# Expert outputs by way of nine DRAM planes, added to the shared output in SBUF

**Trace summary.** One profiled execution on the slowest core, in us unless ns is written; L12 is line 12 of the kernel. 1 busy time (PEld: TensorE's weight loads), 2 busy tenths in 40 slices (PEclk: granted clock), 3 DMA queues, 4 the chain that ended last, 5 costly groups with the idle time before them and its releaser, 6 DMA issues. The chain is left out here.

```text
span 425.7 us, 6851 instructions
## 1 busy us (share of the span) xinstructions
PE 308.6 (73%) x1811; PEld 213.8 (50%) x1811; DVE 255.1 (60%) x828; ACT 165.0 (39%) x396; POOL 265.5 (62%) x282
## 2 busy tenths in 40 slices
PE   3979999873778888369997889696996788890000
PEld 1967888863445544236665556254572455460000
DVE  4844898887798888727775546264463455230094
ACT  2735877752433434124442333232332223210065
POOL 4436565567133332274887878877788888666475
PEclk9998999985699999759999989699798999696555
DMA  8500133222321010143555445555355434322474
GB/s 236 190 26 27 51 111 111 81 82 74 63 25 50 26 50 25 32 131 88 138 162 120 76 88 110 120 116 122 47 110 120 115 69 67 32 26 25 93 202 124
DMA packets 50348, 37.91 MB, mean 89 GB/s; under 512 B 12112, under 2 KB 44880, under 8 KB 50320
## 3 DMA queue, kind: packets, MB, share of 16 engines
q1 hardware_dynamic: 38688, 27.79, 21.7%
q0 software_dynamic: 11264, 8.92, 15.1%
q10 hardware_dynamic: 368, 0.86, 0.7%
HBM read 22.62 MB, written 10.75 MB: 78 GB/s over the span
## 5 line engine op out<-in xcount | busy, mean ns | idle before, releaser
L584 POOL DMA_INDIRECT ffn_sum<-eo,idx_out x64 | 101.1, 1580 | 26.5 <-issue 18.3
L562 POOL DMA_INDIRECT xg<-token_table,idx_in x64 | 68.8, 1074 | 30.9 <-issue 18.3
L1069 ACT ACTIVATE gelu<-bank 128x512 f32<-128x512 f32 x64 | 38.2, 597 | 91.9 <-PE bank L870 89.8
L1456 DVE TENSOR_TENSOR hid<-gelu,bank 128x512 f32<-128x512 f32 x64 | 44.0, 688 | 38.0 <-PE bank L870 37.2
L895 PEld LDWEIGHTS bank<-w_down,hid 128*128 128x128 f32 x512 | 58.9, 192 | 4.6 <-issue 3.7
L895 PE MATMUL bank<-w_down,hid 128*128 128x128 f32 x512 | 60.0, 275 | 0.9 <-issue 0.9
L868 PE MATMUL bank<-xgT_hi,w_gu_hi 128*128 128x512 f16 x128 | 54.6, 426 | 1.5 <-DVE xgT_lo L1421 1.5
L869 PE MATMUL bank<-xgT_lo,w_gu_hi 128*128 128x512 f16 x128 | 54.8, 428 | 0.0
L870 PE MATMUL bank<-xgT_hi,w_gu_lo 128*128 128x512 f16 x128 | 53.9, 421 | 0.0
L546 POOL TENSOR_TENSOR shid<-sgelu,sup 128x512 f32<-128x512 f32 x16 | 20.7, 1294 | 43.7 <-ACT sup L1038 43.7
L1421 DVE TENSOR_TENSOR xgT_lo<-bank,xgT_hi 128x512 f16<-128x512 f32 x16 | 11.1, 692 | 40.8 <-ACT xgT_hi L1060 40.8
(11 more groups left out here) (229 smaller groups left out, 651.6 us busy)
## 6 DMA issues: line engine op xcount, KB each, us to landing
w_gu<-in_w_experts SPq DMA_DIRECT2D x16, 512.0 KB, 4.2
w_down<-in_w_experts SPq DMA_DIRECT2D x16, 256.0 KB, 2.7
x_sb<-in_x SPq DMA_DIRECT2D x8, 256.0 KB, 5.1
xT_now<-xT SPq DMA_DIRECT2D x16, 128.0 KB, 2.0
token_table<-xr SPq DMA_DIRECT2D x16, 128.0 KB, 1.9
xT<-xrT SPq DMA_DIRECT2D x16, 128.0 KB, 2.0
ffn_sum<-sout SPq DMA_DIRECT2D x8, 256.0 KB, 2.3
xT<-ffn_sum SPq DMA_DIRECT2D x8, 256.0 KB, 3.7
```

The costliest lines, as they stand in the source:

```text
L562: nc.gpsimd.indirect_dma_start(out=xg[:, k, t, :], out_offset=None, in_=table[:, :], in_offset=bass.IndirectOffsetOnAxis(ap=idx_in[:, k4, ...
L584: nc.gpsimd.indirect_dma_start(out=acc[:, :], out_offset=bass.IndirectOffsetOnAxis(ap=idx_out[:, k4, t:t + 1], axis=0), in_=eo[:, k, t, :] ...
L1069: nc.scalar.activation(gelu[:, c % 2, :], bank[2 + c % 2][:, :], ACT.Gelu, scale=1.0 / W_UP).then_inc(gelu_done, 1)
L1456: nc.vector.tensor_tensor(hid[:, kk % 2, c, :], gelu[:, c % 2, :], bank[4 + c % 2][:, :], ALU.mult).then_inc(hid_done, 1)
```

**Timings so far.**

| | us |
|---|---|
| median of 3 runs | 428.46 (428.13 to 428.79) |
| the profiled execution's span | 425.7 |
| GpSimd (POOL) busy | 265.5 (62%) |
| TensorE (PE) busy | 308.6 (73%) |
| VectorE (DVE) busy | 255.1 (60%) |
| ScalarE (ACT) busy | 165.0 (39%) |
| GpSimd busy in each stretch of 20 us from 230 to 370 | 15.9 to 16.7 |
| ACT, DVE, POOL busy from 410 to 426 | 9.87, 9.53, 9.63 |
| DMA rate from 400 to 410 | 219 GB/s |

**Reference program.**

```python
scores = softmax(flat_x @ gate_w.T).T
topk_weight, topk_idx = top_k(scores, C)          # C = 512 tokens for each of 16 experts
xg = flat_x[topk_idx]
h = gelu(einsum('ecd,eid->eci', xg, Wg)) * einsum('ecd,eid->eci', xg, Wu)
eo = einsum('eci,edi->ecd', h, Wd) * topk_weight[..., None]
flat_out = zeros_like(flat_x).at[topk_idx.reshape(-1)].add(eo.reshape(-1, d))
shared = gelu(x @ Sg.T) * (x @ Su.T) @ Sd.T
x = x + layernorm(flat_out + shared)
```

**Patch.** Each of `ffn_plane0` to `ffn_plane8` is a DRAM tensor of 4096 x 128 floats (2 MB). All are zeroed by DMAs issued from ScalarE's queue before the attention loop. Experts 0 to 13 share planes 0 to 6 in pairs; experts 14 and 15 have one each. The first expert of a plane writes its rows (bypass), the second adds to them. Planes 0 to 7 are loaded whole and added by VectorE to the shared output, which stays in SBUF (`hsum`, in the memory of `xn`). At the end TensorE copies `hsum` into eight PSUM banks by a product with the identity and accumulates plane 8 on it; the last stage reads PSUM in chunks of 4, 8, 8, 8 and 4 tiles. `place` is the token number with its bits rearranged, so that a plane is read with 16 KB in a row for each partition. There are four buffers for gathered tokens and four for `eo` instead of two, and gathers run four experts ahead. All expert loops are unrolled. In the last stage the mean and the variance come from six operations for a whole chunk instead of one `bn_aggr` for each tile.

```diff
-    acc = nc.dram_tensor("ffn_sum", [TOK, D], F32, kind="Internal").ap()
+    NPL = E // 2 + 1
+    planes = [nc.dram_tensor(f"ffn_plane{m}", [TOK, D], F32, kind="Internal").ap() for m in range(NPL)]
+
+    def plane_of(n):
+        return n // 2 if n < E - 2 else NPL - E + n
+
+    def opens(n):
+        return n == 0 or plane_of(n) != plane_of(n - 1)
+
+    def closing(m):
+        return 2 * m + 1 if m < E // 2 - 1 else E - NPL + m
...
+        hsum = xn[:, :, :, :].rearrange("p g i d -> p (g i d)")[:, 0:TOK].rearrange("p (t d) -> p t d", d=D)
+        arrived = [xT[:, :].rearrange("p (t d) -> p t d", d=D),
+                   early[:, :, :].rearrange("p c n -> p (c n)").rearrange("p (t d) -> p t d", d=D)]
...
+            def load_plane(m):
+
+                n, k = closing(m), m % 2
+                sp.wait_ge(scattered[n % OB], 16 * NS * (n // OB + 1))
+                need(sp, plane_added, 4 * (m - 1))
+                sp.dma_start(arrived[k], planes_v[m]).then_inc(plane_loaded[k], 16)
+
+            for e in range(2, E + 1):
+                if e < E:
+                    sp.wait_ge(gu_hi_ready, e - 1)
+                    sp.wait_ge(gu_lo_ready, e - 1)
+                    sp.dma_start(w_gu[:, e % 2, :], w_experts[e, :, 0:GU]).then_inc(gu_loaded[e % 2], 16)
+                if e > 2:
+                    sp.wait_ge(eo_done, e - 2)
+                    sp.dma_start(w_down[:, (e - 1) % 2, :], w_experts[e - 1, :, GU:]).then_inc(down_loaded[(e - 1) % 2], 16)
+
+                if e >= 6 and e % 2 == 0:
+                    load_plane(e // 2 - 3)
+            for m in range(E // 2 - 2, NPL - 1):
+                load_plane(m)
+
+            sp.wait_ge(scattered[(E - 1) % OB], 16 * NS * (E // OB))
+            sp.wait_ge(plane_added, 4 * (NPL - 2))
+            for i, (lo, hi) in enumerate(LAST_LOADS):
+                sp.dma_start(arrived[0][:, lo:hi, :], planes_v[NPL - 1][:, lo:hi, :]).then_inc(sum_loaded[i], 16)
...
+            def gather(n):
+                k = n % XB
                 pool.wait_ge(idx_step, PER_IDX * (n + 1))
-                need(pool, xg_turned, n - 1)
-                need(pool, kept, n - 1)
-
+                if n >= XB:
+                    pool.wait_ge(xg_turned, n - XB + 1)
+                    pool.wait_ge(kept, n - XB + 1)
                 pool.sem_inc(pool_waited, 1)
                 for t in range(NS):
                     nc.gpsimd.indirect_dma_start(
                         out=xg[:, k, t, :], out_offset=None, in_=table[:, :],
-                        in_offset=bass.IndirectOffsetOnAxis(ap=idx_in[:, k4, t:t + 1], axis=0)).then_inc(gathered[k], 16)
-
-            def scatter(s):
-                n, h, k4 = s
-                k, pair = k4 % 2, 2 * h + k4 // 2
-
-                for g in range(2):
-                    pool.wait_ge(sh_stored[g], 16 * (NG // 2))
-                tail = isinstance(n, int) and n == E - 1
-                if not tail:
-                    pool.wait_ge(eo_scaled, 2 * (n + 1))
-
-                if k == 0:
-                    need(pool, scattered[1], 16 * NS * pair)
-                else:
-                    pool.wait_ge(scattered[0], 16 * NS * (pair + 1))
+                        in_offset=bass.IndirectOffsetOnAxis(ap=idx[:, n, t:t + 1], axis=0)).then_inc(gathered[k], 16)
+
+            def scatter(n):
+                k = n % OB
+
+                if n == 0:
+                    pool.wait_ge(zeroed, 16 * NPL)
+                if n % PLACES == 0:
+                    pool.wait_ge(places_ready, n // PLACES + 1)
+                if not opens(n):
+                    pool.wait_ge(scattered[(n - 1) % OB], 16 * NS * ((n - 1) // OB + 1))
+                if n < E - 1:
+                    pool.wait_ge(eo_scaled, n + 1)
                 pool.sem_inc(pool_waited, 1)
                 for t in range(NS):
-                    if tail:
-                        pool.wait_ge(tail_scaled, t + 2)
+                    if n == E - 1:
+                        pool.wait_ge(tail_scaled, t + 1)
                     nc.gpsimd.indirect_dma_start(
-                        out=acc[:, :], out_offset=bass.IndirectOffsetOnAxis(ap=idx_out[:, k4, t:t + 1], axis=0),
-                        in_=eo[:, k, t, :], in_offset=None, compute_op=ALU.add).then_inc(scattered[k], 16)
-
-            def experts(h, k):
-                if s := stage(h, k, -2, E, E_TURN):
-                    gather(s)
-                if s := stage(h, k, 1, E, E_TURN):
-                    scatter(s)
+                        out=planes[plane_of(n)][:, :],
+                        out_offset=bass.IndirectOffsetOnAxis(ap=place[:, n, t:t + 1], axis=0),
+                        in_=eo[:, k, t, :], in_offset=None,
+                        compute_op=ALU.bypass if opens(n) else ALU.add).then_inc(scattered[k], 16)
...
+            for n in range(AHEAD):
+                gather(n)
+            for n in range(E):
+                if n + AHEAD < E:
+                    gather(n + AHEAD)
+                scatter(n)
...
+            pe.wait_ge(eo_scaled, E - 1)
+            pe.wait_ge(tail_scaled, NS)
+            for b in range(8):
+                if b % 2 == 0:
+                    pe.wait_ge(plane_added, 4 * (NPL - 2) + b // 2 + 1)
+                nc.tensor.matmul(bank[b][:, :], ident[:, :], hsum[:, 4 * b:4 * b + 4, :], start=True, stop=False)
+            for i, (lo, hi) in enumerate(LAST_LOADS):
+                pe.wait_ge(sum_loaded[i], 16)
+                for b in range(lo // 4, hi // 4):
+                    nc.tensor.matmul(bank[b][:, :], ident[:, :], arrived[0][:, 4 * b:4 * b + 4, :],
+                                     start=False, stop=True).then_inc(summed, 1)
...
+            act.wait_ge(zeros_set, 1)
+            for m in range(NPL):
+                act.dma_start(planes[m].rearrange("(q r) d -> q (r d)", q=P).rearrange("q (b n) -> q b n", n=1024),
+                              zeros.unsqueeze(1).to_broadcast([P, 4, 1024])).then_inc(zeroed, 16)
...
+            for n, (lo, hi) in enumerate(LAST):
+                act.wait_ge(fin_shift, n + 1)
+                for i in range(lo, hi):
+                    nc.scalar.activation(hsum[:, i, :], bank[i // 4][:, i % 4 * D:i % 4 * D + D], ACT.Identity,
+                                         bias=fin_less[:, i:i + 1], scale=fin_rstd[:, i:i + 1]).then_inc(fin_normed, 1)
...
+            def add_plane(m, seg):
+
+                t = slice(8 * seg, 8 * seg + 8)
+                dve.wait_ge(plane_loaded[m % 2], 16 * (m // 2 + 1))
+                if m >= 1:
+                    dve.wait_ge(plane_added, 4 * (m - 1) + seg + 1)
+                nc.vector.tensor_tensor(hsum[:, t, :], hsum[:, t, :], arrived[m % 2][:, t, :],
+                                        ALU.add).then_inc(plane_added, 1)
...
+            def scale_out(n):
+                k = n % OB
+
+                if n >= OB:
+                    dve.wait_ge(scattered[k], 16 * NS * (n // OB))
...
+            for n in range(E + 1):
+                later = n + AHEAD + 1
+                m = (n - 5) // 2
+                if n < E:
+                    hidden(n, 0)
+                if later < E:
                     start_slots(later)
+                if n + 1 < E:
+                    weights_lo(n + 1)
+                if n >= 1:
+                    scale_out(n - 1)
+                if n < E:
+                    hidden(n, 1)
+                if n + 1 < E:
+                    tokens_lo(n + 1)
+                    keep_scores(n + 1)
+                if n < E:
+                    hidden(n, 2)
+                if m >= 0:
+                    add_plane(m, 2 * ((n - 5) % 2))
+                if n < E:
+                    hidden(n, 3)
+                if later < E:
                     index(later)
+                    if later % PLACES == PLACES - 1:
+                        places(later // PLACES)
+                if m >= 0:
+                    add_plane(m, 2 * ((n - 5) % 2) + 1)
+            for m in range((E - 5) // 2 + 1, NPL - 1):
+                for seg in range(4):
+                    add_plane(m, seg)
...
+            def last_stats(lo, hi):
+                for i in range(lo, hi):
+                    if i % 4 == 0:
+                        dve.wait_ge(summed, i // 4 + 1)
+                    nc.vector.bn_stats(fin_stat[:, i, :], bank[i // 4][:, i % 4 * D:i % 4 * D + D]).then_inc(fin_step, 1)
```

More of the change, by code:

```diff
@@ L162, in build @@
         rstd2 = sb("rstd2", [P, 2, 4])
+        fin_stat = sb("fin_stat", [P, NT, 6])
+        fin_sums = sb("fin_sums", [P, NT, 2])
+        fin_gap = sb("fin_gap", [P, NT])
+        fin_gap2 = sb("fin_gap2", [P, NT])
+        fin_within = sb("fin_within", [P, NT])
+        fin_veps = sb("fin_veps", [P, NT])
+        fin_rstd = sb("fin_rstd", [P, NT])
+        fin_less = sb("fin_less", [P, NT])
         xr = sb("xr", [P, 2, 2, D])
@@ L290, in build @@
         sh_out_copied = sem("sh_out_copied")
-        sh_stored = [sem(f"sh_stored{i}") for i in range(2)]
+        zeros_set = sem("zeros_set")
```

(266 more changed lines are left out.)

202 lines of the change are left out of this document (43 added, 159 removed).

**Predicted.** The prediction took GpSimd to set the pace from the first scatter to the last landing. Its terms summed as 428.5 - 21 (earlier last landing) + 11 (longer end) + 2 (zeroing) = about 420 us, 80% range 403 to 433.

**Outcome.** The kernel now needs 5.8% more time.

The changed kernel takes 451.99 us (median, 450.25 to 454.28) against 428.62 us of the kernel before timed beside it. The ratio is 1.0576, with a 95% interval of 1.0532 to 1.062. The profiled executions have spans of 448.5 and 425.7 us, a difference of 22.8 us.

A forecast was written before the change was run, and what follows sets the result against it.

The forecast's parts named there:

- The zeroing of 19 MB during attention may delay its small copies by 0 to 6 us; I take 2.: Attention stage: zeroing the planes may delay attention's small copies by 0 to 6 us, taken as 2 us.
- The last landing 21 us earlier: Expert loop on GpSimd: cheaper writing scatters and fewer last waits bring the last landing to 379 us, about 21 us earlier.
- the two prices that the prediction weighed: GpSimd, 36 writing scatters: between a gather's price (49 us) and an adding scatter's (68 us), leaning to the lower.
- The end 11 us longer: After the last landing: plane loads, adds, products, statistics, ACT's tiles and a store take about 36 us, 11 more than before.
- Unrolling and the dropped index copies bring nothing: Expert loops: unrolling and dropped index copies lie off GpSimd's path and bring nothing.
- The prediction's own road to a slower kernel: Near 437 us if writing scatters cost like adding ones and DMA traffic stretches attention and landings; chance of slower 0.21.

**Why the prediction was wrong.**

The forecast was faster, near 420 us (403 to 433); the kernel takes 452 us, 5.8% more than before. The main cause is the zeroing of the nine planes by ScalarE ahead of the attention loop. Put into the kernel before alone, it costs 27.8 us (454.83 against 426.99). With the same nine DMAs issued later by the sync engine, while the ranks of the tokens are searched, the changed kernel takes 426.64 us, the same as before within its interval (a ratio of 0.9954 to 1.0021).

- **"The zeroing of 19 MB during attention may delay its small copies by 0 to 6 us; I take 2."** This step failed. It asked what 19 MB do to other transfers, and not what issuing them does to the engine that issues. The nine DMAs stand in ScalarE's instruction stream, just ahead of the first activation that attention waits for. The stream was held for 30.84 us: the last five issues took 4.7 to 5.5 us each, about the time in which the DMA engines moved 2 MB (405 GB/s). The first gather is 27.9 us late, and 24.6 of these are there already at that activation (57.80 against 33.19 us). With the same DMAs issued by ScalarE one at a time between the steps of the attention loop, the kernel took 431.43 us, about 5 us more than with the zeroing moved out. So the copies' part was within the 0 to 6 us forecast there, if above the 2 taken; the stream's part was missing. With the other terms as measured and this one at 2 us, the sum would be 425 us, inside the range. The Trainium skill, on the page DMA: Bandwidth & Descriptors, in its section Issuing engines are not separate DMA queues, says that the sequencer time of initiating a DMA is "usually small relative to the DMA itself". The issues one at a time agree (0.52 to 0.58 us each, with 8.3 us to the landing); the last five of the nine in a row, each as long as the engines need for its 2 MB, do not.
- **The last landing 21 us earlier, from cheaper scatters that only write and fewer last waits.** Right in mechanism and about in size, once the late start is taken off. From the first gather to the last scatter issued, the time fell by 23.4 us. A writing scatter takes 0.97 us of GpSimd when undisturbed, an adding one 1.56, so the lower of the two prices that the prediction weighed was the right one. With the zeroing moved and all scatters adding, the same stretch took 221.6 us instead of 197.3, and the kernel 17 us more, so the gain is the writing scatters'.
- **The end 11 us longer.** Right in direction, too small: 18.3 us from the last scatter's issue, and 44.1 us from the last landing (404.4 us in the trace) where 36 were forecast. The load of a plane took 7.6 us where 9.6 were estimated. The products, forecast at about 1 us each, took 1.1 at first and 0.88 later. The term that was too small is the last stage itself. It was priced by ScalarE's 13 us of tiles with one chunk's statistics and a store, but from the first statistics to the end it takes 26.6 us, a chain through VectorE, GpSimd's power (the inverse root of the variance), VectorE, ScalarE and an add; before it took 22.4. With the zeroing moved, the load and the adds of the plane of expert 14 were worth 8 us by the traces: without them the first statistics came 11.2 us after the last scatter's issue instead of 19.5.
- **Unrolling and the dropped index copies bring nothing.** Nothing contradicts it: the kernel in which all scatters add has both and gains nothing. They were not tried alone.

The prediction's own road to a slower kernel, near 437 us, asked for writing scatters as costly as adding ones, with traffic that stretches attention and landings. The first did not come, and the loss took another road.

The three differences of the traces are 27.9 - 23.4 + 18.3 = 22.8 us, as the spans have it. The gain of the expert loop was real, the longer end gave more than three quarters of it back, and the zeroing came on top.

**What to carry to other kernels.**

A DMA is also an instruction of the engine that issues it. Before putting large transfers into a compute engine's stream, look what that engine must do next, and put them behind an engine with nothing to issue, or one at a time between its steps. Here the first took the ratio to the kernel before from 1.0576 to 0.9988, and the second took it to 1.011. Ask also when the last partial sum can be read: a plane that can only be loaded whole after its last writer stands on the critical path with its full load, adds and copy, and a cheaper scatter ahead of it earns that much less.

**What the runs showed of the hardware that was not expected.**

- Nine DMAs of 2 MB issued in a row from ScalarE's queue held its instruction stream for 30.8 us; from the sync engine's queue they held that for 33.2 us. Single ones with some steps between them took 0.52 to 0.58 us.
- An indirect DMA that writes 128 rows of 512 bytes took GpSimd 0.97 us when undisturbed, one that adds 1.56 us.
- The zeroing moved 405 GB/s with a DMA share of 1.02. Beside the search for ranks, where the kernel before has a DMA share of only 0.16, it cost nothing that can be seen. Spread over the attention loop, it made a small copy of 128 KB land in 4.6 us (median) instead of 2.0.
